# A GRU recurrence on TensorE: one wait moved from ahead of the loop into each of its 1250 steps

### What does this kernel compute?

```python
def gru(x_seq, W_ih, W_hh, b_ih, b_hh):
    H = W_hh.shape[1]                      # 512
    pre_i = x_seq @ W_ih.T + b_ih
    def step(h, pi):
        ph = h @ W_hh.T + b_hh
        r = jax.nn.sigmoid(pi[:H] + ph[:H])
        z = jax.nn.sigmoid(pi[H:2 * H] + ph[H:2 * H])
        n = jnp.tanh(pi[2 * H:] + r * ph[2 * H:])
        h_new = (1.0 - z) * n + z * h
        return (h_new, h_new)
    _, ys = jax.lax.scan(step, jnp.zeros((H,), x_seq.dtype), pre_i)
    return ys
```

### What does the change do?

The wait for `gru_put_r0` leaves its place ahead of the loop, where it waited once for the first put, and is made in every step, for that step's put, right behind the wait for `gru_high0`.

```diff
             pe.wait_ge(s("gru_init"), 1)
             pe.wait_ge(s("whh_split"), 3)
-            pe.wait_ge(s("gru_put_r0"), 1)
 
             every = ((0, 0), (0, 1), (1, 0), (1, 1))
...
                 for u in range(2):
                     t = 2 * i + u
                     pe.wait_ge(s("gru_high0"), t + 1)
+                    pe.wait_ge(s("gru_put_r0"), t + 1)
                     gru_gate(u, 0, 0, 0, part=1)
                     pe.wait_ge(s("gru_put_nz0"), t + 1)
                     gru_gate(u, 0, 0, 2, part=1)
```

### Where does the old version spend its time?

How to read it: one execution, slowest core, us unless ns; L and a number is a source line. 1 busy time by engine, 2 the same in 40 slices (tenths; PEclk the granted TensorE clock), 3 DMA queues, 4 the chain that set the end, 5 groups by cost and what they waited for, 6 DMA issues and landing times.

```text
span 5025.8 us, 335766 instructions
## 1 busy us (share of the span) xinstructions
PE 4893.7 (97%) x131794; PEld 4218.9 (84%) x131795; DVE 2881.4 (57%) x16350; ACT 1950.6 (39%) x15372; POOL 841.4 (17%) x5071
## 2 busy tenths in 40 slices
PE   7889999999999999999999999999999999999989
PEld 7765569999999999999999999999999445555554
DVE  6551346666666666666666666666666625445551
ACT  0110025555555555555555555555555001122110
POOL 0000002222222222222222222222222000000000
PEclk9999999999999999999999999999999999999989
DMA  1011210000000000000000000000000100011011
GB/s 62 0 67 67 99 49 0 0 0 0 0 0 0 0 0 0 0 0 0 0 0 0 0 0 0 0 0 0 0 0 0 60 17 20 18 36 37 25 50 41
DMA packets 28932, 81.11 MB, mean 16 GB/s; under 512 B 1594, under 2 KB 1834, under 8 KB 28858
## 3 DMA queue, kind: packets, MB, share of 16 engines
q1 hardware_dynamic: 28858, 80.03, 4.3%
HBM read 58.08 MB, written 21.95 MB: 16 GB/s over the span
## 4 chain that ended last, share of the span: by engine, by line
PE 94%; DVE 2%; issue 2%; DVEq 1%; ACT 0%; POOL 0%; DMA 0%; ACTq 0%; SPq 0%; POOLq 0%
PE psum L495 63%; PE psum L567 8%; PE psum L363 5%; PE psum L353 4%; PE psum L579 4%; PE psum L411 3%; PE psum L476 2%; PE psum L553 2%; PE psum L643 2%; DVE r L880 1%; PE psum L426 0%; PE psum L458 0%; DVEq L875 0%; DVE r L879 0%; DVE stat L813 0%
## 5 line engine op out<-in xcount | busy, mean ns | idle before, releaser
L495 PE MATMUL psum<-h,r 128*128 128x16 f16 (+1 forms) x80000 | 3008.5, 181 | 9.6 <-ACT psum L707 4.5
L495 PEld LDWEIGHTS psum<-h,r 128*128 128x128 f16 x80000 | 2639.5, 96 | 11.0 <-DVEq L993 5.2
L495 PE MATMUL psum<-h,hn 128*128 128x16 f16 (+1 forms) x40000 | 2124.3, 177 | 0.0
L495 PEld LDWEIGHTS psum<-h,hn 128*128 128x128 f16 x40000 | 1591.5, 96 | 0.0
L999 DVE TENSOR_TENSOR_SCAN psum<-mul_rz,psum 128x6 f32<-128x6 f32 x5000 | 854.3, 171 | 536.7 <-PE psum L495 488.1
L707 ACT COPY psum<-big 128x2 f32 (+1 forms) x7506 | 1003.3, 163 | 0.0
L315 POOL TENSOR_TENSOR upd_add<-upd,signs 128x4 f32<-128x4 f32 x2500 | 499.3, 200 | 2542.0 <-DVE upd L1018 1779.2
L720 ACT ACTIVATE mul_n<-psum 128x2 f32<-128x2 f32 x2500 | 433.7, 173 | 1123.2 <-DVE psum L999 1123.1
L1018 DVE TENSOR_TENSOR_SCAN upd<-upd_mul,upd_add 128x8 f32<-128x8 f32 x2500 | 418.1, 167 | 300.4 <-ACT upd_mul L725 300.4
L729 ACT ACTIVATE upd_add<-psum 128x2 f32<-128x2 f32 x2500 | 433.1, 173 | 297.5 <-DVE psum L1005 297.5
L1014 DVE TENSOR_TENSOR_SCAN h<-upd_mul,upd_add 128x8 f16<-128x8 f32 x2500 | 425.8, 170 | 169.2 <-POOL upd_add L315 4.4
(11 more groups left out here) (224 smaller groups left out, 2532.7 us busy)
## 6 DMA issues: line engine op xcount, KB each, us to landing
ws<-in_Wl SPq DMA_DIRECT2D x9, 1024.0 KB, 5.4
ws<-in_Wr SPq DMA_DIRECT2D x9, 1024.0 KB, 7.6
edge_counts<-adj SPq DMA_DIRECT2D x2, 3051.8 KB
edge_weights<-big SPq DMA_DIRECT2D x1, 6103.5 KB
adj_rows<-big SPq DMA_DIRECT2D x1, 6103.5 KB
adj<-adj_rows SPq DMA_DIRECT2D x1, 6103.5 KB
big<-edge_counts SPq DMA_DIRECT2D x1, 6103.5 KB
adj<-edge_weights SPq DMA_DIRECT2D x1, 6103.5 KB
```

The source lines that it names most:

```text
L495: m = mm(places, whh16[g][:, part, 2 * kc + k, (2 * c + j) * P:(2 * c + j + 1) * P], state.unsqueeze(1).broadcast_to([P, COPIES, 2 - part] ...
```

### How long did it take before?

| what | before |
|---|---|
| time, median of 3 (lowest to highest) | 5034.47 us (5028.03 to 5036.53) |
| the profiled execution: time, span | 5028.03 us, 5025.8 us |
| PE busy | 4893.7 us (97%) |
| PEld busy | 4218.9 us (84%) |
| DVE / ACT / POOL busy | 2881.4 / 1950.6 / 841.4 us |
| share of the chain that ended last: PE | 94%, of which line 495 (the GRU's matmuls) 63% |

### What did the forecast say?

TensorE's matmuls and weight loads were taken to bound the recurrence, at 2.56 us per step. One added wait instruction of about 13 ns in each of 1250 steps gave +16 us, or 5051 us, range 5030 to 5086 us.

### Faster or slower?

The edit cost 1.1% of the run time.

The kernel became slower: 5087.23 us (median, 5083.84 to 5092.3) against 5035.99 us for the kernel before beside it; the ratio is 1.0106, 95% interval 1.0092 to 1.0119. That is about 51 us, or 41 ns for each of the 1250 steps on average. The prediction was +16 us with a range up to 5086 us.

What follows compares the result with a forecast made beforehand.

Steps and rivals of the forecast that it cites:

- dearer case: In the GRU recurrence on TensorE's queue: the added wait costs twice 13 ns or more per step, giving 5070 to 5085 us.
- The wait never delays by data: At each step's start: the copy waited for ended 0.35 us before the step began, so data delays nothing.
- A second wait ahead of the same matmul is an instruction of its own: On TensorE's queue: a lone wait rides on its matmul, a second one ahead of it is a separate instruction, one per step.
- Its price is about 13 ns: On TensorE's queue: 25.8 ns per load and matmul pair, so 12.9 ns per instruction; over 1250 steps +16 us.
- It lies behind the wait that binds and is exposed in all 1250 steps: At each step's start: the added wait follows the one for the state's high part, unhidden, 1250 times about 13 ns.
- The place is tight: At the step boundary: 20 loads take 0.55 us against 0.52 at pace; the step's first starts right behind the high part.
- TensorE doesn't catch up: In the recurrence: TensorE, busy all but 6 to 9 us of 3200, does not regain the added time later.
- Strongest way to the other side: At each step's start: handling a satisfied wait costs nothing, as on VectorE; time stays at 5034 us; within 0.2% given 0.34.

### Why was the prediction wrong?

The direction was right, the size was not: +16 us was forecast, +51 us measured, and 5087 us lies just outside the range that was given. The prediction also named a dearer case, at least twice 13 ns in every step behind the wait that binds, 5070 to 5085 us. That this lies near the measured time is luck: half of the steps paid nothing, and the others paid 93 ns each, over three times the 28 ns per step that 5070 us stands for. The main cause is this: **the added wait became an instruction of its own, and in the first step of each pass of TensorE's two-step loop it stands behind the loop's branch, where TensorE's queue of instructions is hardly ahead of the array: the wait instruction begins 76 ns ahead of the load that it precedes. It delays the step's first weight load by 82 ns, 625 times.** With the wait in the first step alone the kernel took 5086.23 us beside 5022.4 us before; with it in the second step alone, 5017.99 us.

- *The wait never delays by data.* Right. The copy it waits for (ScalarE's put for gate r, half 0) ends 0.34 us before the high part of the state is written (the part that a step's first matmuls read), before and after. The prediction gave 0.35 us to the step's start; to the step's first load it was 0.39 us.
- *A second wait ahead of the same matmul is an instruction of its own.* Right: 1250 more instructions on the page, and one record of 51 ns per step. The Trainium skill ("Perfetto Trace Analysis", section "Identifying Dependency Chains") says that an instruction that waits on several engines may have EventSemaphore instructions put ahead of it; the trace agrees, with the two waits here on VectorE and ScalarE and one such record per step.
- *Its price is about 13 ns, the time of one instruction at the pace of load and matmul pairs.* Wrong, and this term sank the sum. That pace (25.8 ns per pair) was read from a stretch without any wait instruction, so it prices none. Behind the branch, one such wait brings the first load from 362 to 444 ns after the branch's start, and one more wait instruction to 551 ns: 82 ns and 107 ns, not 13. In the other steps the price is nothing.
- *It lies behind the wait that binds and is exposed in all 1250 steps.* Wrong. The written order of the two waits isn't the order in the queue: in the trace the step's first weight load itself carries the wait for the high part, and the added one stands ahead of it. In the second step of a pass it is worked off while earlier matmuls still run, 349 ns ahead of that load, and costs nothing. One more wait in the middle of all 1250 steps left the time at 5027.98 us beside 5022.4 us, a ratio of 1.001 (1.0 to 1.002).
- *The place is tight: the step's first load starts right behind the high part, so what is added isn't hidden.* Right, but for half the reason. The load comes 54 ns behind the high part's end in either step, and yet only the first step of a pass pays. There a second chain ends at nearly the same moment: counted from the branch's start, the branch takes 207 ns, a register operation ends at 310 ns, the high part ends at 308 ns, and the load starts at 362 ns. In 78 of 623 passes the load was already 43 ns late before the change. So what is added to the second chain shows nearly in full: the first wait instruction costs 82 ns and the next one 107 ns. The prediction read the first chain only; the branch isn't on the page, but the trace has its records.
- *TensorE doesn't catch up.* Right. Two steps took 5.100 us without any loss (wait in the second step only) and 5.193 us after (medians): of 93 ns, 82 are the late load and 11 are added behind it (over the next 35 loads the step falls 17 ns further behind, the pause in mid-step where the high part of the state's other half is waited for gives 11 back by shrinking from 36 to 25 ns, and 5 come again right behind it). 625 times 93 ns is 58 us, between the +51 us measured for the change and the +62 us (ratio 1.0123 of 5022.4 us) measured with the wait in the first step alone.
- *Strongest way to the other side: a satisfied wait costs nothing, as on VectorE.* This held at both places measured where the wait instruction began about 290 to 350 ns ahead of the load behind it, the second step's start and the middle of a step. It failed behind the branch.

In the two traces the loop grew by 54.5 us and not by 58, as the 78 late loads of the kernel before take about 3 us off the difference. The spans differ by 61.9 us, 7 us more than the loop; 6.5 of these lie behind the loop. They are not the added wait's: with the wait in the second step alone, where the loop lost nothing, the part behind the loop was also 5.3 us longer than before. Their cause stays open.

### What carries over to other kernels?

Price a wait or any small instruction by where it stands in its engine's queue: in this kernel it was free where the queue was some 300 ns ahead, and cost 82 ns (the first) and 107 ns (the next) right behind a loop's branch, where the next work was due at once. Look there first when a loop runs hundreds of times, and put extra waits into a later step of an unrolled pass, or into its middle. A longer pass is no safe way out (ten steps in a pass took 6157 us): measure it, and look at the instruction queue's traffic.

### What did the runs show of the hardware?

- A compare and branch on TensorE's queue took 207 ns, and the first load came 362 ns after its start. The Trainium skill gives about 108 ns for a compare and branch ("Advanced Engine Details and Errata", section "Control Flow Timing"); the measurement decides.
- A wait instruction's record is 51 ns long; two in a row began 106 ns apart. What fills the 55 ns between them no record shows.
- A loop of two steps fetched nothing anew (the trace has no packet on the instruction queue from 704 to 3917 us, and 57 in the whole run), one of ten steps fetched ten packets of 16 KB a pass, and its branch took a median of 4.2 us. The Trainium skill ("Runtime: NRT & Kernel Launch", section "Instruction fetch mechanics") says that instructions come in 16 KiB blocks and that a taken branch to a target outside the two that are held has to fetch it first; the 16 KB per packet and the longer branch agree.
